# The norm's statistics moved from VectorE to ScalarE and GpSimd, and a quantiser's step made with a second operand in PSUM

## The edit

The two row statistics (`bn_stats` and `bn_aggr` on VectorE) go. ScalarE now makes the sum of each row by a Copy with `accum_out`, and, once GpSimd has made minus the mean of it, the sum of squares about the mean by a Square with that bias and `accum_out`. GpSimd turns this sum into variance plus epsilon ahead of its power. The step of both quantisers becomes a `scalar_tensor_tensor` whose second operand is a strip of 1e-12 in PSUM, where it was a `tensor_scalar` with the constant. In GpSimd's list `pool_value` moves from third place to first.

```diff
-class QuantApart(Quant):
+class QuantLeast(Quant):
     def dve_step(self, dve, t):
         u = t.slot
         dve.wait_ge(self.am, done(t))
+        dve.scalar_tensor_tensor(self.step[:, u], self.amax[:, u], 1 / 6, self.least[:, 0:self.blocks + 1],
+                                 ALU.mult, ALU.max).then_inc(self.st, 1)
+
+class QuantApart(QuantLeast):
+    def dve_step(self, dve, t):
         dve.wait_ge(self.xq, free(t))
-        dve.tensor_scalar(self.step[:, u], self.amax[:, u], 1 / 6, 1e-12, ALU.mult, ALU.max).then_inc(self.st, 1)
+        super().dve_step(dve, t)
...
-        nq = Quant(ph, "nq", U * D, 1.0, work=[ps[:, 7, :]],
+        nq = QuantLeast(ph, "nq", U * D, 1.0, work=[ps[:, 7, :]],
...
+        least = spare[:, at[-1] + 64:at[-1] + 128]
+        fq.least = nq.least = least
...
+            def row_sums(p):                                     # ScalarE
+                act.wait_ge(s_xin[p.slot], landed(p))
+                act.wait_ge(s_away, free(p))
+                act.wait_ge(s_sq, prev(p))
+                for k in range(U):
+                    ins = act.activation(junk[:, k], xin[:, p.slot, k], ACT.Copy, accum_out=sums[:, p.slot, k:k + 1])
+                ins.then_inc(s_sum, 1)
+
+            def row_squares(p):
+                act.wait_ge(s_away, done(p))
+                act.wait_ge(s_sum, done(p))
+                act.wait_ge(s_ve, free(p))
+                for k in range(U):
+                    ins = act.activation(junk[:, k], xin[:, p.slot, k], ACT.Square, bias=away[:, p.slot, k:k + 1],
+                                         accum_out=squares[:, p.slot, k:k + 1])
+                ins.then_inc(s_sq, 1)
...
-                                  (4, even(upper)), (7, even(quantised_hi)), (K + 8, weights_hi),
+                                  (4, even(upper)), (0, even(row_sums)), (1, even(row_squares)), (7, even(quantised_hi)), (K + 8, weights_hi),
...
-            def statistics(t):                                   # VectorE
-                u, k = t.slot4 // 2, t.slot4 % 2
-                dve.wait_ge(s_xin[u], landed(Tile(t.n // 2, u, t.n // 4)))
-                dve.bn_stats(stats[:, u, k], xin[:, u, k]).then_inc(s_stats, 1)
-
-            def variance(p):
-                dve.wait_ge(s_stats, U * p.n + U + LAG)
-                through(dve, s_pass)
-                for k in range(U):
-                    ins = dve.bn_aggr(mv[:, p.slot, k], stats[:, p.slot, k])
-                ins.then_inc(s_mv, 1)
-                dve.wait_ge(s_mv, done(p))
-                dve.wait_ge(s_shift, free(p))
-                dve.tensor_scalar(away[:, p.slot], mv[:, p.slot, :, 0], -1.0, None, ALU.mult)
-                dve.tensor_scalar(ve[:, p.slot], mv[:, p.slot, :, 1], EPS_LN, None, ALU.add).then_inc(s_ve, 1)
+            dve.memset(least, 1e-12).then_inc(s_least, 1)
+            dve.wait_ge(s_least, 1)
...
-            pipeline(dve, TILES, [(0, statistics),
-                                  (K + 1, swish),
+            pipeline(dve, TILES, [(K + 1, swish),
                                   (K + 2, maxima),
-                                  (1, even(variance)),
...
+            def mean(p):                                         # GpSimd
+                pool.wait_ge(s_sum, done(p))
+                pool.wait_ge(s_sq, free(p))
+                through(pool, s_pass)
+                pool.tensor_scalar(away[:, p.slot], sums[:, p.slot], -1 / D, None, ALU.mult).then_inc(s_away, 1)
+
             def rsqrt(p):
+                pool.wait_ge(s_sq, done(p))
+                through(pool, s_pass)
+                pool.tensor_scalar(ve[:, p.slot], squares[:, p.slot], 1 / D, EPS_LN, ALU.mult, ALU.add).then_inc(s_ve, 1)
                 pool.wait_ge(s_ve, done(p))
...
-            pipeline(pool, TILES, [(K + 1, swish),
+            pipeline(pool, TILES, [(K + 4, lambda t: fq.pool_value(pool, t)),
+                                   (K + 1, swish),
+                                   (1, even(mean)),
                                    (2, even(rsqrt)),
-                                   (K + 4, lambda t: fq.pool_value(pool, t)),
                                    (5, even(part_lo)),
```

More of the change, by code:

```diff
@@ L521, in phase_norm_ffn @@
         flat = lambda v: v.rearrange("p k d -> p (k d)")
-        stats = ph.sb("stats", [P, LAG, U, 6])
-        mv = ph.sb("mv", [P, LAG, U, 2])
+        sums, squares = ph.sb("sums", [P, LAG, U]), ph.sb("squares", [P, LAG, U])
+        junk = ph.sb("junk", [P, U, D], F16)
         ve, away, rstd, shift = (ph.sb(n, [P, LAG, U]) for n in ("ve", "away", "rstd", "shift"))
@@ L536, in phase_norm_ffn @@
                         rstep=[spare[:, at[u]:at[u] + FF // BLK] for u in range(LAG)])
-        nq = Quant(ph, "nq", U * D, 1.0, work=[ps[:, 7, :]],
+        nq = QuantLeast(ph, "nq", U * D, 1.0, work=[ps[:, 7, :]],
                    rstep=[spare[:, at[LAG + u]:at[LAG + u] + U * D // BLK] for u in range(LAG)])
+        least = spare[:, at[-1] + 64:at[-1] + 128]
+        fq.least = nq.least = least
         stage = nq.val[:].rearrange("p u k -> p (u k)")
         s_xin, s_turn, s_qturn, s_hT = (ph.slot_sems(n) for n in ("xin", "turn", "qturn", "hT"))
-        s_stats, s_mv, s_ve, s_rstd, s_shift, s_xn, s_hi, s_lo, s_pass = ph.sems(
-            "stats mv ve rstd shift xn hi lo pass")
+        s_sum, s_sq, s_ve, s_rstd, s_shift, s_xn, s_hi, s_lo, s_pass = ph.sems(
+            "sum sq ve rstd shift xn hi lo pass")
         s_up, s_th, s_h = ([ph.sem(f"{n}{k}") for k in range(2)] for n in ("up", "th", "h"))
-        s_upc, s_down, s_g, s_const, s_whi, s_wlo = ph.sems("upc down g const whi wlo")
+        s_upc, s_down, s_g, s_const, s_whi, s_wlo, s_least, s_away = ph.sems("upc down g const whi wlo least away")
         s_stage = [ph.sem(f"stage{n}") for n in range(len(jobs))]
@@ L614, in _ @@
         def _(act):
-            prime(act, s_xn, s_hi, *s_th, s_upc, s_g)
+            prime(act, s_sum, s_sq, s_xn, s_hi, *s_th, s_upc, s_g)
             fq.prime_act(act)
             nq.prime_act(act)
+            def row_sums(p):
[13 more added lines that the diff above has]
+                ins.then_inc(s_sq, 1)
             def normalise(p):
@@ L668, in _ @@
         def _(dve):
-            prime(dve, s_stats, s_mv, s_ve, s_h[1])
+            prime(dve, s_h[1])
             fq.prime_dve(dve)
             nq.prime_dve(dve)
-            def statistics(t):
-                u, k = t.slot4 // 2, t.slot4 % 2
-                dve.wait_ge(s_xin[u], landed(Tile(t.n // 2, u, t.n // 4)))
-                dve.bn_stats(stats[:, u, k], xin[:, u, k]).then_inc(s_stats, 1)
-            def variance(p):
-                dve.wait_ge(s_stats, U * p.n + U + LAG)
-                through(dve, s_pass)
-                for k in range(U):
-                    ins = dve.bn_aggr(mv[:, p.slot, k], stats[:, p.slot, k])
-                ins.then_inc(s_mv, 1)
-                dve.wait_ge(s_mv, done(p))
-                dve.wait_ge(s_shift, free(p))
-                dve.tensor_scalar(away[:, p.slot], mv[:, p.slot, :, 0], -1.0, None, ALU.mult)
-                dve.tensor_scalar(ve[:, p.slot], mv[:, p.slot, :, 1], EPS_LN, None, ALU.add).then_inc(s_ve, 1)
+            dve.memset(least, 1e-12).then_inc(s_least, 1)
+            dve.wait_ge(s_least, 1)
             def maxima_norm(p):
@@ L729, in _ @@
         def _(pool):
-            prime(pool, s_rstd, s_shift, s_lo, s_h[0])
+            prime(pool, s_ve, s_away, s_rstd, s_shift, s_lo, s_h[0])
             fq.prime_low(pool)
             nq.prime_low(pool)
+            def mean(p):
[3 more added lines that the diff above has]
+                pool.tensor_scalar(away[:, p.slot], sums[:, p.slot], -1 / D, None, ALU.mult).then_inc(s_away, 1)
             def rsqrt(p):
+                pool.wait_ge(s_sq, done(p))
+                through(pool, s_pass)
+                pool.tensor_scalar(ve[:, p.slot], squares[:, p.slot], 1 / D, EPS_LN, ALU.mult, ALU.add).then_inc(s_ve, 1)
                 pool.wait_ge(s_ve, done(p))
@@ L738, in rsqrt @@
                 pool.wait_ge(s_rstd, done(p))
+                pool.wait_ge(s_away, done(p))
                 pool.tensor_tensor(shift[:, p.slot], away[:, p.slot], rstd[:, p.slot], ALU.mult).then_inc(s_shift, 1)
```

## What the kernel has to compute

```python
def _layernorm(x, axis=-1, eps=1e-05):
    m = jnp.mean(x, axis=axis, keepdims=True)
    v = jnp.var(x, axis=axis, keepdims=True)
    return (x - m) / jnp.sqrt(v + eps)

def fp4_quant_dequant(x):                     # blocks of 16 along the last dim
    xb = x.reshape(shape[:-1] + (shape[-1] // BLOCK, BLOCK))
    scale = jnp.max(jnp.abs(xb), axis=-1, keepdims=True) / 6.0
    scale = jnp.maximum(scale, jnp.float32(1e-12))
    xn = xb / scale
    idx = jnp.searchsorted(_MID, jnp.abs(xn))
    q = _GRID[idx] * jnp.sign(xn) * scale
    ...
xn = _layernorm(x)                            # 8192 x 256
gate = fp4_linear(xn, w_gate)                 # 704 wide
y = fp4_linear(xn, w_up)
h = jax.nn.silu(gate) * y
g = _silu(fp4_linear(h, w_down))              # x = x + retention(xn) * g
```

## The kernel as it stood

| | |
|---|---|
| median of three runs | 1916.29 us |
| the profiled execution's own time | 1917.14 us |
| its span in the trace | 1915.3 us |
| the stage that changes | about 940 to 1490 us of the span |
| VectorE busy, 1300 to 1400 us | 91.52 us |
| TensorE busy in the same 100 us | 71.03 us, granted clock 1.00 |
| GpSimd busy in the same 100 us | 63.58 us |
| ScalarE busy in the same 100 us | 50.12 us |
| all engines, share of the whole span | TensorE 73%, VectorE 77%, ScalarE 63%, GpSimd 63% |

### Its profile

The page is one execution under the profiler, slowest core; times in us unless marked ns, Lnnn a source line. Parts: engine busy times, 40 slices in busy tenths (PEclk is TensorE's granted clock), DMA queues, the critical chain, the costliest instruction groups (busy, mean ns, idle before and its releaser), DMA issues. The chain is left out here.

```text
span 1915.3 us, 63179 instructions
## 1 busy us (share of the span) xinstructions
PE 1390.9 (73%) x21895; PEld 953.8 (50%) x21896; DVE 1473.2 (77%) x3767; ACT 1199.0 (63%) x3126; POOL 1205.7 (63%) x1248
## 2 busy tenths in 40 slices
PE   3469999798897355455266777766787689998857
PEld 3435555465564244344134444444455466666646
DVE  7877777665564798888489999999995578888848
ACT  8638888656665687888245454555453467777746
POOL 6658777633333887765246666666675477777747
PEclk9999999999999777777589999999999999999969
DMA  8537767789996576665424444444444112222229
GB/s 260 189 121 194 194 190 195 174 186 201 214 219 184 168 195 181 163 165 154 108 63 95 95 95 93 89 89 94 89 82 92 48 48 52 51 53 49 54 75 291
DMA packets 495361, 256.33 MB, mean 134 GB/s; under 512 B 359358, under 2 KB 484865, under 8 KB 494721
## 3 DMA queue, kind: packets, MB, share of 16 engines
q1 hardware_dynamic: 482658, 219.11, 47.2%
q0 software_dynamic: 12576, 35.67, 6.1%
HBM read 79.52 MB, written 73.44 MB: 80 GB/s over the span
## 5 line engine op out<-in xcount | busy, mean ns | idle before, releaser
L213 PE MATMUL ps<-all_late,l_xq_T 128*128 128x352 f16 x1536 | 256.9, 320 | 121.7 <-DVE ffn_h L697 93.3
L213 PEld LDWEIGHTS ps<-all_late,l_xq_T 128*128 (+1 forms) x1536 | 148.5, 100 | 216.3 <-DVE ffn_h L697 113.8
L213 PE MATMUL ps<-l0moe_W,all_xT_all 128*128 128x16 f16 (+2 forms) x1152 | 190.6, 312 | 38.5 <-ACT all_xT_all L889 22.3
L1421 POOL TENSOR_TENSOR all_late<-experts_se,all_mhalf 128x4 f32<-128x4 f32 (+1 forms) x77 | 76.5, 994 | 160.0 <-DVE experts_se L1530 153.8
L608 PE MATMUL ps<-all_late,ffn_hT 128*128 128x256 f16 x1088 | 132.3, 276 | 58.6 <-ACT l_xq_T L655 57.5
L396 ACT ACTIVATE ffn_fq_big<-ps 128x704 bf16<-128x704 f32 x64 | 48.5, 757 | 191.3 <-DVE ps L389 191.3
L754 POOL TENSOR_TENSOR ffn_h<-ffn_th,ffn_up 128x352 f32<-128x352 f32 x64 | 59.6, 931 | 164.7 <-DVE ps L389 164.7
L2274 POOL TENSOR_TENSOR all_late<-ret_pm,all_late 128x512 f16<-128x512 f32 x128 | 145.7, 1160 | 19.3 <-ACT all_late L2180 19.3
L608 PEld LDWEIGHTS ps<-all_late,ffn_hT 128*128 128x128 f16 x1088 | 102.7, 99 | 92.8 <-ACT l_xq_T L655 61.8
L213 PEld LDWEIGHTS ps<-l0moe_W,all_xT_all 128*128 128x128 f16 x1152 | 84.0, 100 | 120.5 <-ACT all_xT_all L889 26.0
L213 PE MATMUL ps<-moe_E,experts_gT 128*128 x864 | 119.1, 279 | 15.8 <-DMA experts_gT<-slots_dram 11.5
(11 more groups left out here) (296 smaller groups left out, 4689.3 us busy)
## 6 DMA issues: line engine op xcount, KB each, us to landing
rows_dram<-all_late SPq DMA_DIRECT2D x72, 256.0 KB, 2.5
ret_v<-ret_vpad SPq DMA_DIRECT2D x256, 64.0 KB
front_xin<-x SPq DMA_DIRECT2D x16, 512.0 KB, 4.3
x_dram<-front_x SPq DMA_DIRECT2D x16, 512.0 KB, 5.0
all_late<-x_dram SPq DMA_DIRECT2D x64, 128.0 KB
z_dram<-all_late SPq DMA_DIRECT2D x64, 128.0 KB
both_zin<-z_dram SPq DMA_DIRECT2D x16, 512.0 KB, 4.5
both_xin<-x SPq DMA_DIRECT2D x16, 512.0 KB, 4.1
```

What stands on the lines that cost most here:

```text
L213: mm = pe.matmul(out, lhs[a], rhs[b], start=first and n == 0, stop=last and n == 2, skip_group_check=True)
L1421: pool.tensor_tensor(rows[:, n % 4, which, :, 0], se[:, u, which], power[:, which], ALU.pow).then_inc(s_time, 1)
```

## Forecast, written ahead of the run

VectorE bounds the kernel before at 8.2 us per tile, TensorE after at 6.85; 49 x 1.35 saves 66 us, emptying gives 2 more, filling costs about 2: 1850 us, range 1836 to 1880.

## Timing with the edit

The kernel now needs 4.8% less time.

The changed kernel takes 1824.71 us (median of four runs, 1823.34 to 1825.66) against 1916.06 us before (four runs): 0.952 of it, with a 95% interval of 0.951 to 0.954. The profiled execution's own time is 1825.66 us, its span 1823.7 us. The forecast was faster, 1850 us in 1836 to 1880; the kernel gained 91 us, not 66.

The account below looks back on a forecast made before the run.

Parts of the forecast that it names:

- VectorE set the pace before: Steady part before the change: VectorE busy 91.52 of 100 us sets the pace, 8.2 us per tile.
- the 899 ns of the step: VectorE's step of 45 elements: mostly waiting for GpSimd's instruction; about 0.2 us with PSUM, 0.7 us less per tile.
- the 1061 ns of minus the mean: VectorE's two-element minus-mean: a tensor_scalar on SBUF read as waiting until GpSimd's instruction ends.
- VectorE's wait for the value: VectorE's wait for GpSimd's value, 19.5 us over 37 tiles, should mostly go because the value comes first.
- about 5.8 us per tile: VectorE after the change: its 7.5 us per tile become about 5.8 with the shorter step and statistics gone.
- TensorE set the pace then: After the change TensorE, with its 0.83 us wait for ScalarE's output, sets the pace at 6.6 to 6.8 us.
- 6.6 to 6.8 us per tile: TensorE per tile: two projections of 1.96 us, a down product of 2.03 us and a 0.83 us wait, nothing shortened.
- 6.85 us: Time taken per tile after the change, because ScalarE and GpSimd stay below TensorE but in order and near the limit.
- about 49 tiles: Tiles counted as passing at 8.2 us; 49 x 1.35 gives 66 us saved.
- 2 us more from the emptying of the pipeline and 2 us lost in the filling: Pipeline ends: emptying gives 2 us more; filling costs about 2 through the longer way over ScalarE and GpSimd.
- 5.3 to 5.7 us per tile: ScalarE after the change: from 4.1 us, plus two passes like the 597 ns one and something for the sums.
- GpSimd's 5.5 us: GpSimd per tile after the change: small operations added raise it from 5.2 to about 5.5 us.

## Afterwards

### Why the forecast had the direction and missed the size

The main cause of the 91 us: ahead of the change VectorE, with its own work, its waits inside small operations and its wait for the value that GpSimd makes, needed 8.22 us per tile; the change brought that below what TensorE needs, and TensorE with its wait for ScalarE's output set 6.50 us. With the statistics off VectorE and GpSimd's value first in its list, but the old step, the kernel already took 1826.01 us, against 1824.71 us with all three parts. The statistics alone gave 24 us and the order alone 33 us. The new step alone gave 40 us (1875.63 us, 7.49 us per tile), and on top of the other two nothing that can be measured. Whether it would do as much together with only one of them isn't shown.

- The forecast had VectorE set the pace before. Right. Shortening the step alone by 0.7 us shortened the tile by 0.73 us.
- It read the 899 ns of the step (45 elements) and the 1061 ns of minus the mean (two elements) as waits for GpSimd's instruction. Right. The step of the norm, of the same form, took 167 ns in the kernel before, where GpSimd stood still beside it, and 515 ns in the changed kernel with the old step, where it met a running GpSimd operation. With the least value in SBUF instead of PSUM the changed kernel's two steps took 358 and 500 ns instead of 195 and 177. The Trainium skill, SBUF — State Buffer, "Who interferes with whom", says that a VectorE instruction with two SBUF inputs contends with a GpSimd instruction that reads SBUF, and that the one that issued first makes the other wait. The trace of that run agrees: such a step started at 1203.61 us, after GpSimd's operation (1202.82 us), and ended at 1204.04 us, 0.06 us after it. The form with a constant waited in the same way: in the changed kernel with the old step it ended 0.05 us after the GpSimd operation beside it.
- It expected VectorE's wait for the value mostly to go, since that now comes first. Right, and undervalued. It was booked beside the rest, but it is part of what makes the statistics pay: with them moved and the value left third, a tile took 7.82 us, as GpSimd's variance, power and shift stood between VectorE's last operation and the value that its next step waits for. The single gains per tile, 0.40 us (statistics) and 0.55 us (value), add up to 0.95 us, and together they gave 1.72 us. The waits inside the steps shrank too: the step of 45 elements took 1123 ns with the statistics alone, 861 ns with the order alone and 338 ns with both.
- It put VectorE at about 5.8 us per tile after the change. Right: with ScalarE's output made earlier, so that VectorE was busy 98% of the time, it was 5.84 us.
- It had TensorE set the pace then. Right. Moving ScalarE's output ahead of its second sigmoid, with no operation added or removed, took the tile to 5.96 us and the kernel to 1793.17 us.
- It added up two projections of 1.96 us, a down product of 2.03 us and a wait of 0.83 us, and had 6.6 to 6.8 us per tile for TensorE. This step failed: the sum, 6.78 us, takes durations for a period. The bars of matmuls overlap, and their ends are modelled: back to back the two projections run 3.74 us, and a down product ends 0.16 us after the projections behind it have begun. From start to start it is 6.44 us, 0.34 us less. The trace of before had that number, in the stretch where its pipeline empties and VectorE has less to do:

```profile
1431.93 2.03 PE L608 MATMUL ps<-all_late,ffn_hT 128*128 128x256 f16 x17 [0.83 <-ACT l_xq_T L655]
1433.80 3.74 PE L213 MATMUL ps<-all_late,l_xq_T 128*128 128x352 f16 x24
1438.37 2.03 PE L608 MATMUL ps<-all_late,ffn_hT 128*128 128x256 f16 x17 [0.83 <-ACT l_xq_T L655]
```

- On top of the sum it took 6.85 us, for engines that run in order and near their limit. That small margin was about right: the tile took 6.50 us, 0.06 us over the 6.44, as TensorE's wait for the output was 0.89 us in the mean. In all, 0.35 us too much per tile are 17 us over the 49 tiles of the forecast.
- It counted about 49 tiles, 2 us more from the emptying of the pipeline and 2 us lost in the filling. Undersized. The loop's 39 tiles saved 67 us; outside them the stage saved 18 us ahead and 10 us behind, and nothing was lost in the filling: the first output of the stage came at 1009.6 us instead of 1019.3. 95 us in all is worth 55 tiles at 1.72 us. That is 10 us more. Of it 3.5 us were lost again behind the stage; a lower granted clock (0.66 for 0.83) in the first 10 us there goes with 1.55 us of them. Why it was lower isn't shown.
- It put ScalarE at 5.3 to 5.7 us per tile, with two passes like one of 597 ns and something for the sums. Too high, without effect on the time: 76.35 us busy of 100 at 6.50 us a tile is 5.0 us, and from start to start the two sums take 0.40 and 0.49 us. GpSimd's 5.5 us was right (85.90 of 100, 5.6 us).

### What to carry to other kernels

When one engine is relieved, take the next period from starts in a stretch of the same trace where the relieved engine has little to do, not from a sum of durations that overlap. Before work is moved to another engine, follow what that engine must deliver to the first, and put the delivery ahead of the new work in its list. A very short operation with a long mean is worth comparing with the end of what the neighbour engine runs.

### What the runs showed of the hardware

A VectorE operation of 45 or 33 elements that takes its inputs from SBUF took 338 to 1123 ns in the mean where it met running GpSimd operations, 166 to 167 ns where GpSimd stood still (the norm's step before the change, and with the statistics alone moved), and 170 to 196 ns with one input in PSUM. `tensor_scalar` with a constant and two tensor operands in SBUF hardly differed (338 and 515 against 358 and 500 ns). On ScalarE a pass of 256 elements with `accum_out` took 442 (Copy) and 501 ns (Square with bias), and a separate read of the accumulator 194 to 227 ns; from one such pair to the next it was 0.40 and 0.49 us.
